# A graph kernel: the dense first rows beside the sort's gather, the dense third-layer rows beside the mean's gathers

## The chip, the cores and the metric

The program runs on one core of a Trainium2 chip. The metric is the device time of one execution in microseconds (us), the median of several. All tensors are float32; N = 100,000 nodes, E = 50,000 edges, 64 features.

## The reference, cut to what matters

Four graph layers run one after the other; each takes node rows of 64 features, adds a layer's output and normalises each row.

```python
x = layernorm(x + mean_layer(x, edge_weight1, src, dst))         # rows x1
x = layernorm(x + gated_layer(x, two gated convolutions))        # rows x2
x = layernorm(x + attention_layer(x, edge_attr_16))              # rows x3
x = layernorm(x + weighted_mean_layer(x, edge_weight))           # the output
```

A node that no edge enters gets nothing from the sums over edges, so its row in each layer is a function of its own row alone. The kernel computes these values densely for all nodes, in 98 chunks of 1024 rows: x1, then h1 = relu of one product of x1 (the first gated convolution without edges), then z, the x2 row without edges (a second product of h1, relu, plus x1, normalised), then the x3 row without edges (a product, a softplus, a product, two normalisations). Rows of nodes that edges do enter are computed from the sorted edges and put over the dense ones afterwards by scatters.

## The kernel before, in words

The program is a chain of phases with a barrier between each two of them (class `Phase`). Within a phase each engine has its own list of instructions, written out by hand in order; semaphores join the lists, and what stands behind a wait in a list waits too. The phases that the change touches are these.

`sort_edges` (tag ka) sorts the 50,000 edges by target with a merge network on VectorE and TensorE. Then comes the payload gather: for each of 98 blocks of 512 edges, GpSimd issues four indirect DMAs (128 rows each) into `two`, ScalarE copies (`put_first`, `index`), VectorE chooses one of two rows (three small instructions), and the SP queue stores `out_row` to `edges`. TensorE has nothing to do in this part. `segments` (tag fl) follows and computes flags per edge; it is not touched.

`mean_runs` (tag ma) has again 98 steps. Each step does one block of edges: GpSimd issues eight indirect DMAs into `ends` (four rows sets for source, four for target), ScalarE scales them (`pay`), TensorE transposes (`turn`), VectorE runs a scan, TensorE multiplies (`mix`), and a row is normalised and stored to `x1_run`. The same step does one chunk of dense first rows: load `xn`, transpose (`first_turns`), copy, product (`one_node.multiply`), add the bias (`n_add`), square, reduce, root, scale: x1. Then `widen` and a store to `x1_tab`; `h_turns`, `h_copy`, `h_hide`, `h_relu`, `h_rows`, `h_keep` and a store to `h1_tab`; `z_multiply`, `z_add` (bias, relu, plus x1, centring), `z_squares`, `z_reduce`, `z_scale` and a store to `x2_tab`.

`spread_mean` (tag mb) sorts the edges a second time, by source, while GpSimd already scatters the runs of `x1_run` into `x1_tab` (per block one small copy `put_i` and four indirect DMAs). After the sort 98 steps run: in each one chunk of the dense third-layer rows (class `LoneRows`: transpose, product, softplus on ScalarE in three passes, product, two normalisations, eight scaled copies in `finish`), in every second one a group of the small network on edge features (class `EdgeMlp`: transpose, copy, product, five ScalarE passes, one VectorE pass, product, 49 groups), and one more scatter block, until all 98 are out. SP issues the loads of the runs 29 blocks ahead, then waits for the sort (`net.shift_codes`), then goes on step by step.

In all these phases buffers are double: a gather into block n+2 waits until block n has been transposed or chosen.

Of the kernel before, what the change touches and what calls it, by code (L numbers as in the profile page):

```python
# [620 lines left out]
def sort_edges(nc, a, st):  # L621
# [5 lines left out]
    with Phase(nc, "ka") as ph:  # L627
# [12 lines left out]
        gathered, stored = ([ph.sem(f"{n}{s}") for s in (0, 1)] for n in ("gathered", "stored"))  # L640
        block = ph.ctx.enter_context(nc.Block())
# [6 lines left out]
        def _(sp):  # L648
# [19 lines left out]
            def step(n, i, s, first, last):  # L668
                sp.wait_ge(chosen, n + 1)
                hold(sp, ph.passed)  # L670
                sp.dma_start(st["edges"][bass.ds(n * BLOCK, BLOCK)].rearrange("(t p) w -> p t w", p=P), out_row[s][:]
                             ).then_inc(stored[s], 16)

            over_pairs(sp, BLOCKS, step)
# [4 lines left out]
        def _(pool):  # L679
            nc.gpsimd.iota(slot_i[:].rearrange("p (t two) -> p t two", two=2), pattern=[[1, PAIRS], [0, 2]], base=0,  # L680
                           channel_multiplier=PAIRS).then_inc(drawn, 1)
            net.draw()
            pool.wait_ge(rows_out, 16)
# [17 lines left out]
        def _(dve):  # L701
# [12 lines left out]
            net.unpack(dve)  # L714

            def step(n, i, s, first, last):
# [13 lines left out]
            over_pairs(dve, BLOCKS, step)  # L730

        @block.scalar
        def _(act):
            act.wait_ge(dst_loaded, n_loads)
# [10 lines left out]
            def index(n, i, s):  # L745
                if not fresh(n):
                    act.wait_ge(gathered[s], 64 * i)
                nc.scalar.activation(pair_i[s][:], pair_of[:, bass.ds(n * G, G)], ACT.Copy).then_inc(indexed, 1)  # L748

            def put_first(n, i, s):  # L750
                act.wait_ge(gathered[s], 64 * (i + 1))
                if not fresh(n):
                    act.wait_ge(stored[s], 16 * i)
                nc.scalar.activation(out_row[s][:], two[s][:, :, 0:ROW], ACT.Copy).then_inc(first_put, 1)

            def step(n, i, s, first, last):
                put_first(n, i, s)
                if there(n + 2, BLOCKS):
                    index(*ahead(n, i, s, 2))

            act.wait_ge(kept, 1)
            for s in (0, 1):
                index(s, 0, s)
            over_pairs(act, BLOCKS, step)

        @block.tensor
        def _(pe):
            net.turn(pe)
            for k, (sheet, arr, ready) in enumerate(SHEETS):
                net.turn_sheet(pe, bank[2 + k], sheet, ready).then_inc(sheets, 1)  # L770

# [307 lines left out]
def mean_runs(nc, a, st):  # L1079
# [3 lines left out]
    with Phase(nc, "ma") as ph:  # L1083
# [7 lines left out]
        xn = [ph.sb(f"xn{s}", [P, R, D]) for s in (0, 1)]  # L1091
        first_square = ph.sb("first_square", [P, R, D])
        first_var, first_root, first_rstd = (ph.sb(n, [P, R]) for n in ("first_var", "first_root", "first_rstd"))
        row_i, wide = ph.sb("row_i", [P, CHUNKS, R], I32), [ph.sb(f"wide{s}", [P, R, D + 2]) for s in (0, 1)]
        one_node = NodeStage(nc, ph, st, "n1")
        h_t, h_rows_t, h_out = ph.sb("h_t", [P, BLOCK]), ph.sb("h_rows_t", [P, BLOCK]), [
            ph.sb(f"h_out{s}", [P, R, D]) for s in (0, 1)]
        z, z_out = ([ph.sb(f"{n}{s}", [P, R, D]) for s in (0, 1)] for n in ("z", "z_out"))
        z_square = ph.sb("z_square", [P, R, D])
        z_total, z_centre, z_var, z_root, z_rstd = (ph.sb(f"z_{n}", [P, R]) for n in (  # L1100
            "total", "centre", "var", "root", "rstd"))
        (indexed, paid, turned, copied, scanned, mixed, added, squared, reduced, rooted, finished, chain, n_squared,
         n_reduced, n_rooted, n_chain, drawn, widened, labelled, h_turned, h_copied, hidden, softened, h_back, h_kept,
         z_done, z_added, z_used, z_centred, z_squared, z_reduced, z_rooted, z_finished, z_chain) = ph.sems(
             "indexed paid turned copied scanned mixed added squared reduced rooted finished chain n_squared n_reduced "
             "n_rooted n_chain drawn widened labelled h_turned h_copied hidden softened h_back h_kept z_done z_added "
             "z_used z_centred z_squared z_reduced z_rooted z_finished z_chain")
        gathered, same_in, stored, x_in, wide_stored, h_stored, z_stored = (
            [ph.sem(f"{n}{s}") for s in (0, 1)] for n in (
                "gathered", "same_in", "stored", "x_in", "wide_stored", "h_stored", "z_stored"))  # L1110
        block = ph.ctx.enter_context(nc.Block())
        turn_b, mix_b = bank[0:2], bank[2]
        first_turn, first_out, h_turn, h_bank, z_bank = bank[3:8]

        @block.sync
        def _(sp):
# [7 lines left out]
            def load_x(n, i, s):  # L1124
                if not fresh(n):
                    sp.wait_ge(one_node.turned, n - 1)
                    hold(sp, ph.passed)
                sp.dma_start(flat(xn[s][:]), table_rows(x, first_node(st, n))).then_inc(x_in[s], 16)

# [5 lines left out]
            def store_wide(n, i, s):  # L1135
                sp.wait_ge(widened, n + 1)
                if not there(n + 1, CHUNKS):
                    sp.wait_ge(wide_stored[0], 16 * (i + 1))
                hold(sp, ph.passed)
                sp.dma_start(table_rows(st["x1_tab"], first_node(st, n)), flat(wide[s][:])).then_inc(wide_stored[s], 16)  # L1140

            def store_h(n, i, s):
                sp.wait_ge(h_kept, n + 1)
                if not there(n + 1, CHUNKS):
                    sp.wait_ge(h_stored[0], 16 * (i + 1))
                hold(sp, ph.passed)
                sp.dma_start(table_rows(st["h1_tab"], first_node(st, n) + st["RUN"]), flat(h_out[s][:])
                             ).then_inc(h_stored[s], 16)

            def store_z(n, i, s):  # L1150
                sp.wait_ge(z_finished, n + 1)
                if not there(n + 1, CHUNKS):
                    sp.wait_ge(z_stored[0], 16 * (i + 1))
                hold(sp, ph.passed)
                sp.dma_start(table_rows(st["x2_tab"], first_node(st, n) + st["RUN"]), flat(z_out[s][:])
                             ).then_inc(z_stored[s], 16)

            def step(n, i, s, first, last):
                if there(n + 2, BLOCKS):
                    load_x(*ahead(n, i, s, 2))  # L1160
                    load_same(*ahead(n, i, s, 2))
                store_wide(n, i, s)
                if not fresh(n, 1):
                    store(n - 1, i + s - 1, 1 - s)
                if not fresh(n):
                    store_z(n - 2, i - 1, s)
                store_h(n, i, s)

            for s in (0, 1):
                load_x(s, 0, s)  # L1170
                load_same(s, 0, s)
            over_pairs(sp, BLOCKS, step, head=4)
            store(BLOCKS - 1, BLOCKS // 2 - 1, 1)
            for s in (0, 1):
# [2841 lines left out]
```

## Time and profile before

| | us |
|---|---|
| median of three runs | 7669.8 (7656.56 to 7670.99) |
| the profiled execution | 7662.69 |
| its span, first to last instruction | 7661.0 |
| busy in the span: TensorE | 3942.0 (51%) |
| VectorE | 5262.3 (69%) |
| ScalarE | 3849.5 (50%) |
| GpSimd | 5131.8 (67%) |

Times in the profile are in us from the start of the span. PE is TensorE, PEld its weight loads, DVE VectorE, ACT ScalarE, POOL GpSimd, SPq the queue of SyncE. L12 is line 12 of the kernel. No engine is busy all the time: the phases have different limits, so each has to be read alone. The phases that matter here lie at 232 to 733 (payload gather of ka), 804 to 1896 (ma) and 1899 to 2889 (mb); all that comes after 2889 is not touched.

### The profile page before, as it was taken

To read this page: it belongs to the slowest core of one execution; us is meant where nothing else is said; L and a number is where in the kernel's file an instruction comes from. 1 tells how busy PE (TensorE), PEld (TensorE's weight loads), DVE (VectorE), ACT (ScalarE), POOL (GpSimd) and SP (SyncE) were. 2 spreads that over 40 slices of the span, in tenths; PEclk is the share of its full clock that TensorE was granted. 3 is DMA by queue.
4 is the path that set the end of the run, shared out by engine and by line. 5 is a ranking of instruction groups with operands and counts; after the bars stand their busy time and mean duration, and the time that the engine had idled before them with its cause. 6 is when DMAs were issued, how large, how long until landed. Compare 5 with 4: busy or idle time off the path is not lost. (4 is left out here: it accounts for less than half of the span.)

```text
span 7661.0 us, 107330 instructions
## 1 busy us (share of the span) xinstructions
PE 3942.0 (51%) x17071; PEld 2808.2 (37%) x17071; DVE 5262.3 (69%) x10055; ACT 3849.5 (50%) x10108; POOL 5131.8 (67%) x5069
## 2 busy tenths in 40 slices
PE   1000577676155555666675666566666588622222
PEld 1000455554033433444444444233333366422222
DVE  5211788888589986776887888677777688633333
ACT  0000466665089993226886666566666555411110
POOL 0576677775677617776765777577777666677777
PEclk9999888887577776666667777676666799855555
DMA  1112344444144434444554555222122399622222
GB/s 45 19 24 43 105 142 149 146 145 126 44 126 128 132 104 107 115 114 120 135 133 123 141 138 139 66 55 55 55 55 56 100 278 274 199 61 62 58 58 54
DMA packets 955526, 810.37 MB, mean 106 GB/s; under 512 B 540412, under 2 KB 688108, under 8 KB 955094
## 3 DMA queue, kind: packets, MB, share of 16 engines
q1 hardware_dynamic: 798648, 628.74, 27.0%
q0 software_dynamic: 156800, 180.84, 11.1%
q14 instruction: 60, 0.49, 0.0%
q8 instruction: 18, 0.29, 0.0%
HBM read 525.56 MB, written 294.03 MB: 107 GB/s over the span
## 5 line engine op out<-in xcount | busy, mean ns | idle before, releaser
L1007 POOL DMA_INDIRECT ka_two<-pairs,ka_pair_i x392 | 371.2, 947 | 284.0 <-ACT ka_pair_i L748 161.2
L1007 POOL DMA_INDIRECT ab_two<-att_rows,ab_pair_i x392 | 399.6, 1019 | 227.2 <-issue 179.3
L3071 POOL DMA_INDIRECT x_tab<-ab_out,ab_put_i x392 | 458.9, 1171 | 135.8 <-issue 135.8
L1618 POOL DMA_INDIRECT x_tab<-mb_run,mb_put_i x392 | 400.8, 1023 | 206.0 <-issue 95.4
L1007 POOL DMA_INDIRECT ga_ends<-x_tab,ga_src_i x392 | 437.0, 1115 | 139.6 <-issue 106.1
L1007 POOL DMA_INDIRECT gb_ends<-h_tab,gb_src_i x392 | 403.1, 1028 | 175.2 <-issue 109.1
L1007 POOL DMA_INDIRECT aa_ends<-x_tab,aa_src_i x392 | 386.6, 986 | 189.9 <-issue 102.5
L1007 POOL DMA_INDIRECT sa_ends<-x_tab,sa_src_i x392 | 380.1, 970 | 189.0 <-issue 115.5
L1007 POOL DMA_INDIRECT ma_ends<-in_x,ma_dst_i x392 | 413.3, 1054 | 119.6 <-issue 113.8
L3959 PE MATMUL bank<-ident,sb_pay 128*65 128x128 f32 x392 | 109.4, 434 | 741.0 <-DVE sb_pay L3846 741.0
L1007 POOL DMA_INDIRECT ma_ends<-in_x,ma_src_i x392 | 391.3, 998 | 135.2 <-issue 126.3
L3814 POOL DMA_INDIRECT out<-sb_out,sb_put_i x392 | 392.6, 1001 | 122.4 <-issue 121.2
L1007 POOL DMA_INDIRECT sb_ends<-h_tab,sb_src_i x392 | 377.4, 963 | 140.1 <-issue 118.8
L3959 PEld LDWEIGHTS bank<-ident,sb_pay 128*65 128x65 f32 x392 | 70.5, 220 | 759.5 <-DVE sb_pay L3846 759.5
L3841 DVE TENSOR_TENSOR sb_weighed<-sb_ends,coef 128x512 f32<-128x512 f32 x98 | 67.9, 693 | 403.8 <-DMA sb_ends<-h_tab,sb_src_i 403.8
L3933 ACT ACTIVATE sb_root<-sb_var,eps 128x4 f32<-128x4 f32 x98 | 29.1, 297 | 607.8 <-DVE sb_var L3871 607.8
L2976 PE MATMUL bank<-w_att,aa_ends_t 128*128 128x196 f32 x784 | 216.6, 436 | 205.8 <-ACT aa_ends_t L2905 199.2
L721 DVE TENSOR_TENSOR ka_second<-ka_two,ka_key_of 128x4 f32<-128x4 f32 x98 | 16.7, 170 | 409.0 <-DMA ka_two<-pairs,ka_pair_i 409.0
L3399 PE MATMUL bank<-w_out,ab_soft 64*128 64x64 f32 x784 | 150.9, 352 | 253.6 <-DVE ab_soft L3160 253.6
L3389 PE MATMUL bank<-ab_both,w_join 128*64 128x512 f32 x196 | 192.9, 1088 | 170.3 <-DVE ab_both L3152 170.3
L2976 PEld LDWEIGHTS bank<-w_att,aa_ends_t 128*128 128x128 f32 x784 | 178.3, 252 | 262.0 <-ACT aa_ends_t L2905 232.6
L949 PE MATMUL bank<-ident,fl_key 98*98 98x98 f32 x2 | 0.6, 386 | 523.0 <-DVE fl_key L838 523.0
(609 smaller groups left out, 16230.5 us busy)
## 6 DMA issues: line engine op xcount, KB each, us to landing
att_rows<-aa_term SPq DMA_DIRECT2D x98, 268.0 KB
x_tab<-ma_wide SPq DMA_DIRECT2D x98, 264.0 KB
ma_xn<-in_x SPq DMA_DIRECT2D x98, 256.0 KB
h_tab<-ma_h_out SPq DMA_DIRECT2D x98, 256.0 KB, 2.5
x_tab<-ma_z_out SPq DMA_DIRECT2D x98, 256.0 KB, 2.4
mb_l_x<-x_tab SPq DMA_DIRECT2D x98, 256.0 KB, 2.8
mb_l_res<-x_tab SPq DMA_DIRECT2D x98, 256.0 KB, 2.9
x_tab<-mb_l_out SPq DMA_DIRECT2D x98, 256.0 KB, 2.1
```

What stands on the lines that cost most here:

```text
L721: v.tensor_tensor(second[s][:], two[s][:, :, 0], key_of[:, cols], ALU.not_equal).then_inc(marked, 1)
L949: return nc.tensor.transpose(out, sheet[:, c:c + 1].broadcast_to([B, B]), ident[0:B, 0:B])
L1007: nc.gpsimd.indirect_dma_start(dst, None, table, bass.IndirectOffsetOnAxis(ap=index[:, q:q + 1], axis=0)).then_inc(sem, 16)
L1618: nc.gpsimd.indirect_dma_start(st["x1_tab"], bass.IndirectOffsetOnAxis(ap=put_i[s][:, q:q + 1], axis=0), run[s][:, q, :], None, bounds_che ...
L2976: ins = nc.tensor.matmul(qkv_b[q // 2][:, q % 2 * QW:(q % 2 + 1) * QW], ends_t[s][:, q * P:(q + 1) * P], st["w_att"][:], start=True, stop= ...
L3071: nc.gpsimd.indirect_dma_start(st["x3_tab"], bass.IndirectOffsetOnAxis(ap=put_i[s][:, q:q + 1], axis=0), out[s][:, q, :], None, bounds_che ...
L3389: nc.tensor.matmul(join_b[0:D, :], st["w_join"][:], both[t.s][:], start=True, stop=True).then_inc(joined, 1)
L3399: ins = nc.tensor.matmul(out_b[:, q * D:(q + 1) * D], soft[:, q * P:(q + 1) * P], st["w_out"][0:D, 0:D], start=True, stop=True)
L3814: nc.gpsimd.indirect_dma_start(dest, bass.IndirectOffsetOnAxis(ap=put_i[s][:, q:q + 1], axis=0), out[s][:, q, :], None, bounds_check=N - 1 ...
L3841: nc.vector.tensor_tensor(weighed[:], ends[s][:], coefficients(st, n), ALU.mult).then_inc(weighing, 1)
L3933: nc.scalar.activation(root[:], var[:], ACT.Sqrt, scale=1.0 / D, bias=st["eps"][:]).then_inc(rooted, 1)
L3959: ins = nc.tensor.transpose(turn_b[s][0:K, q * P:(q + 1) * P], pay[s][:, q, :], ident[:])
```

## The change

- A new class `FirstNodes` holds the whole chain of dense first rows (x1, h1, z) and its stores. Its steps run in the payload gather of `sort_edges` instead of in `mean_runs`. Two additions of a bias on VectorE become products on TensorE: after each product of a 128x128 slice a second matmul adds `once` times a bias matrix into the same bank.
- `LoneRows` (dense third-layer rows) moves from `spread_mean` to `mean_runs`. Its addition `move`, which GpSimd did, becomes `move_here` on VectorE. The roots of the edge rows in `mean_runs` are taken as exp(-0.5 ln) on ScalarE, since the softplus needs that table of functions; the reciprocal on VectorE goes.
- `spread_mean` keeps the sort, the scatter (now a plain loop of 98 blocks) and `EdgeMlp`. SP loads 36 runs ahead before it waits for the sort, 29 before.

```diff
@@ sort_edges @@
+        nodes = FirstNodes(nc, ph, st, a["x"], (bank[5], bank[2:4], bank[4], bank[6], bank[7]))
...
+            def step(t):                                  # SP
+                nodes.load(sp, t.ahead(2))
+                nodes.store_wide(sp, t)
+                nodes.store_z(sp, t.ahead(-2))
+                store(t)
+                nodes.store_h(sp, t)
...
+            def step(t):                                  # VectorE
+                nodes.reduce(dve, t)
+                nodes.z_reduce(dve, t.ahead(-2))
+                nodes.scale(dve, t)
+                nodes.z_scale(dve, t.ahead(-2))
+                choose(t)
+                nodes.z_add(dve, t.ahead(-1))
...
+            def step(t):                                  # ScalarE
+                nodes.copy(act, t.ahead(1))
+                nodes.take_root(act, t)
+                nodes.z_take_root(act, t.ahead(-2))
+                put_first(t)
+                index(t.ahead(2))
+                nodes.h_copy(act, t)
+                nodes.widen(act, t)
+                nodes.h_relu(act, t)
+                nodes.squares(act, t.ahead(1))
+                nodes.h_keep(act, t)
+                nodes.z_squares(act, t.ahead(-1))
...
+            def step(t):                                  # TensorE
+                nodes.turn(pe, t.ahead(1))
+                nodes.multiply(pe, t.ahead(1))
+                nodes.h_turns(pe, t)
+                nodes.h_hide(pe, t)
+                nodes.h_rows(pe, t)
+                nodes.z_multiply(pe, t)
@@ FirstNodes @@
+    def four_products(self, out, rows_t, weight, bias):
+        for r in range(4):
+            o = slice(r * P, (r + 1) * P)
+            self.nc.tensor.matmul(out[:, o], rows_t[:, o], weight, start=True, stop=False)
+            ins = self.nc.tensor.matmul(out[:, o], self.once[:], bias[:], start=False, stop=True)
+        return ins
...
+    def multiply(self, pe, t):
...
+        pe.wait_ge(self.copied, t.n + 1)
...
+    def h_hide(self, pe, t):
...
+        pe.wait_ge(self.h_copied, t.n + 1)
...
+    def h_rows(self, pe, t):
...
+        pe.wait_ge(self.softened, t.n + 1)
@@ mean_runs @@
+            def step(t):                                  # VectorE
+                lone.sum_first(dve, t)
+                at(reduce, t.ahead(-1))
+                lone.soften(dve, t.ahead(2))
+                lone.norm(dve, t)
+                at(add, t)
+                at(scale, t.ahead(-1))
+                lone.add(dve, t.ahead(1))
+                at(scan, t.ahead(1))
+                lone.move_here(dve, t.ahead(1))
+                lone.sum_second(dve, t)
...
+            def step(t):                                  # ScalarE
+                lone.root_second(act, t.ahead(-1))
+                lone.root_first(act, t)
+                at(take_root, t.ahead(-1))
+                lone.finish(act, t.ahead(-1))
+                at(label, t)
+                at(pay, t.ahead(1))
+                at(index, t.ahead(3))
+                at(copy, t.ahead(1))
+                lone.log_part(act, t.ahead(3))
+                at(squares, t)
+                lone.square_second(act, t)
+                lone.square_first(act, t.ahead(1))
+                lone.copy(act, t.ahead(5))
...
+            def step(t):                                  # TensorE
+                lone.multiply(pe, t.ahead(1))
+                at(mix, t)
+                lone.turn(pe, t.ahead(5))
+                at(turn, t.ahead(1))
+                lone.join(pe, t.ahead(4))
@@ spread_mean @@
             def step(t):                                  # SP
-                lone.store(sp, t.ahead(-1))
-                lone.load(sp, t.ahead(7))
-                lone.load_res(sp, t.ahead(2))
+                mlp.load_attr(sp, t.n, t.i, t.s, t.fresh(2), last(t))
                 load(t.ahead(EARLY))
 
             EARLY = 36
-            for n in range(EARLY - 7):
+            for n in range(EARLY):
                 load(At(n, n // 2, n % 2, 2))
...
-            def step(t):                                  # GpSimd
-                lone.move(pool, t.ahead(1))
-                scatter(t.ahead(EARLY))
...
+            over_ring(pool, BLOCKS, scatter, 2, 0, 2)
```

## Rows read from the trace of the kernel before

**Rows 1.** Busy time by stage: PE, PEld, DVE, ACT, POOL; clock, DMA share, GB/s.
```profile
230.00:732.00 502.00, 0.32 (x2) 0.02 (x1) 57.41 (x294) 36.43 (x197) 371.15 (x392) 1.00 0.19 24
806.00:1890.00 1084.00, 767.32 (x4116) 595.42 (x4116) 888.61 (x1757) 672.69 (x1957) 804.51 (x784) 0.80 0.45 143
2100.00:2630.00 530.00, 271.00 (x1221) 202.93 (x1220) 472.02 (x742) 477.01 (x1349) 397.82 (x403) 0.71 0.44 131
```

**Rows 2.** Tile ka_two: duration ns min/median/max, first and last start us.
```profile
L1007 POOL DMA_INDIRECT ka_two<-pairs,ka_pair_i x392: 942/947/1152, 232.1 to 726.7; - x196
```

**Rows 3.** Mean phase: the same for tile ma_ends; then waits of POOL: total, times, longest.
```profile
L1007 POOL DMA_INDIRECT ma_ends<-in_x,ma_dst_i x392: 943/947/1466, 811.9 to 1864.0; - x196
...
POOL ma_ends L1007 <- issue: 240.1, 739, 3.3
```

**Rows 4.** Timeline, PE at the high clock: start us, us, instruction, idle before it.
```profile
1299.81 1.13 PE L1503 MATMUL bank<-ma_h_rows_t,w_pair 128*128 128x512 f32 x2 [0.69 <-ACT ma_h_rows_t L1397]
1301.72 0.66 PE L1508 MATMUL bank<-ident,ma_h_t 128*128 128x128 f32 x4 [0.78 <-ACT ma_h_t L1404]
1302.21 1.12 PE L1515 MATMUL bank<-w_pair,ma_h_t 128*128 128x128 f32 x8
1303.17 0.60 PE L1036 MATMUL bank<-ident,ma_xn 128*128 128x128 f32 x4
...
6303.74 0.60 PE L1036 MATMUL bank<-ident,sa_xn 128*128 128x128 f32 x4
6305.03 1.12 PE L3701 MATMUL bank<-sa_n_rows_t,w_sage 128*128 128x512 f32 x2 [0.69 <-ACT sa_n_rows_t L3643]
```

**Rows 5.** Timeline, PE at the low clock, one step later in the mean phase.
```profile
1308.72 1.06 PE L1495 MATMUL bank<-ident,ma_n_out 128*128 128x128 f32 x4
1310.47 2.07 PE L1503 MATMUL bank<-ma_h_rows_t,w_pair 128*128 128x512 f32 x2 [0.69 <-ACT ma_h_rows_t L1397]
1313.32 1.11 PE L1508 MATMUL bank<-ident,ma_h_t 128*128 128x128 f32 x4 [0.78 <-ACT ma_h_t L1404]
1314.23 1.91 PE L1515 MATMUL bank<-w_pair,ma_h_t 128*128 128x128 f32 x8
```

**Rows 6.** Busy time by stretch, as in Rows 1: a later phase (sa), then the mean phase.
```profile
6300.00:6320.00 20.00, 17.34 (x114) 13.42 (x114) 18.45 (x31) 11.90 (x30) 14.22 (x15) 1.00 0.91 284
1050.00:1070.00 20.00, 12.93 (x86) 9.91 (x87) 18.67 (x38) 14.24 (x43) 15.31 (x16) 1.00 0.50 157
```

**Rows 7.** Groups of instructions, 830 to 1860: xcount, busy us, mean ns.
```profile
L1284 DVE TENSOR_REDUCE ma_z_var<-ma_z_square 128x8 f32<-128x512 f32 x94 | 64.5, 686 | 32.2 <-ACT ma_z_square L1416 26.2
```

**Rows 8.** Timeline of POOL in the second sort: starts of two scatter blocks.
```profile
2073.57 0.20 POOL L1613 COPY mb_put_i<-tail_put 128x4 int32<-128x4 int32 x1
...
2079.49 0.21 POOL L1613 COPY mb_put_i<-tail_put 128x4 int32<-128x4 int32 x1
```

**Rows 9.** Tile mb_run; then timeline: POOL's wait for the first load behind the sort.
```profile
L1618 POOL DMA_INDIRECT x_tab<-mb_run,mb_put_i x392: 967/982/1309, 1919.1 to 2638.0; - x196
...
2102.89 0.98 POOL L1618 DMA_INDIRECT x_tab<-mb_run,mb_put_i  x1 [3.23 <-DMA mb_run<-x_run]
```

**Rows 10.** Timeline, pieces of one EdgeMlp group at the low clock.
```profile
2859.26 0.42 PE L1838 MATMUL bank<-ident,mb_attr 128*128 128x128 f32 x1
...
2860.32 1.22 PE L1848 MATMUL bank<-mb_mlp_attr_t,mb_mlp_w 128*128 128x128 f32 x4 [0.63 <-ACT mb_mlp_attr_t L1814]
...
2866.67 0.60 ACT L1820 ACTIVATE mb_mlp_z<-bank,mb_mlp_b 128x128 f32<-128x128 f32 x2
...
2869.74 1.22 PE L1856 MATMUL bank<-mb_mlp_w,mb_mlp_soft 128*128 128x128 f32 x4 [6.50 <-DVE mb_mlp_soft L1799]
```

**Rows 11.** Timeline: a GpSimd issue that starts just behind a VectorE instruction.
```profile
1311.85 0.69 DVE L1275 SCALAR_TENSOR_TENSOR ma_z<-ma_z,ma_n_out 128x512 f32<-128x512 f32 x1
1311.92 1.45 POOL L1007 DMA_INDIRECT ma_ends<-in_x,ma_dst_i  x1 [0.30 <-issue]
```

**Rows 12.** Tile ga_ends: the first load of the phase behind mb.
```profile
L1896 SPq DMA_DIRECT2D ga_ends<-x_run x98: 572/580/658, 2889.3 to 3432.3; - x98
```

More of the change, by code:

```diff
@@ L714, in _, with choose @@
             net.unpack(dve)
-            def step(n, i, s, first, last):
+            nodes.begin(dve)
+            def choose(t):
+                if not t.inside(BLOCKS):
+                    return
+                n, i, s = t.n, t.i, t.s
                 cols = bass.ds(n * G, G)
@@ L1150, in store_z @@
[L1150 to L1174, printed above, removed]
-                store_z(CHUNKS - 2 + s, CHUNKS // 2 - 1, s)
+            def step(t):
+                lone.store(sp, t.ahead(-1))
+                lone.load(sp, t.ahead(7))
+                lone.load_res(sp, t.ahead(2))
+                at(load_same, t.ahead(2))
+                at(store, t.ahead(-1))
@@ L1236, in scale @@
                     dve.wait_ge(stored[s], 16 * i)
-                steps.then(nc.vector.reciprocal(rstd[:], root[:]))
                 hold(dve, ph.passed)
@@ L1484, in mix @@
                 ins.then_inc(mixed, 1)
-            def first_turns(n, i, s):
-                one_node.turn(pe, n, s, xn[s], first_turn, (x_in[s], 16 * (i + 1)))
-            def h_turns(n, s):
-                pe.wait_ge(one_node.finished, n + 1)
-                if not fresh(n, 1):
-                    pe.wait_ge(h_copied, n)
-                for r in range(4):
-                    ins = nc.tensor.transpose(h_turn[:, r * P:(r + 1) * P], flat(one_node.out[s][:, 2 * r:2 * r + 2, :]),
-                                              ident[:])
-                ins.then_inc(h_turned, 1)
@@ L1499, in h_hide @@
-            def h_hide(n):
-                pe.wait_ge(h_copied, n + 1)
-                if not fresh(n, 1):
-                    pe.wait_ge(h_kept, n)
-                nc.tensor.matmul(h_bank[:], st["w_pair"][1][:], h_rows_t[:], start=True, stop=True).then_inc(hidden, 1)
-            def h_rows(n):
-                pe.wait_ge(softened, n + 1)
-                for r in range(4):
-                    ins = nc.tensor.transpose(h_bank[:, r * P:(r + 1) * P], h_t[:, r * P:(r + 1) * P], ident[:])
-                ins.then_inc(h_back, 1)
@@ L1511, in z_multiply @@
-            def z_multiply(n):
-                if not fresh(n, 1):
-                    pe.wait_ge(z_added, n)
-                for r in range(4):
-                    ins = nc.tensor.matmul(z_bank[:, r * P:(r + 1) * P], h_t[:, r * P:(r + 1) * P], st["w_pair"][2][:],
-                                           start=True, stop=True)
-                ins.then_inc(z_done, 1)
-            def step(n, i, s, first, last):
-                more = there(n + 1, BLOCKS)
-                if more:
-                    first_turns(*ahead(n, i, s, 1))
-                mix(n, i, s)
-                if more:
-                    one_node.multiply(pe, n + 1, first_out, st["w_pair"][0][:])
-                    turn(*ahead(n, i, s, 1))
-                h_turns(n, s)
-                h_hide(n)
-                h_rows(n)
-                z_multiply(n)
@@ L2565, in move, with move_here @@
         self.nc.gpsimd.tensor_tensor(res[:], res[:], over_rows(self.st["rows"][:, self.st["B_LNB"], :]), ALU.add
+                                     ).then_inc(self.moved, 1)
+    def move_here(self, dve, t):
+        if not t.inside(self.count):
+            return
+        dve.wait_ge(self.res_in[t.slot(2)], 16 * (t.use(2) + 1))
+        res = self.res[t.slot(2)]
+        self.nc.vector.tensor_tensor(res[:], res[:], over_rows(self.st["rows"][:, self.st["B_LNB"], :]), ALU.add
                                      ).then_inc(self.moved, 1)
```

574 lines of the change are left out of this document (296 added, 278 removed).

## The prediction

> **What bounds the kernel now.** The phases are closed off by barriers, so I read each for itself. First the busy time by stage [rows 1]: in the payload gather of the first sort only GpSimd works (371.15 of 502 us), in the mean phase VectorE (888.61 of 1084) and GpSimd (804.51) are the fullest, in the second half of mb ScalarE (477.01 of 530) and VectorE (472.02).
>
> Then the gathers. In the sort the 98 blocks run from 232.1 to 726.7, 5.1 us each: four issues of 0.947 us with the gaps between them [rows 2]. In the mean phase the last of 784 issues starts at 1864.0, the first row of the span that I count from is 806: about 10.8 us a step. GpSimd's waits there are 240.1 us of "issue" over 739 gaps [rows 3], 0.32 us a gap, and with 804.51 us of work that fills the phase: **GpSimd never waits for data, it is the bound of the mean phase**. At the shortest, eight issues of 0.947 + 0.30 us make 10.0 us. In mb the scatter alone goes at 5.92 us a block [rows 8]; behind the sort the last 69 of the 98 blocks take from 2102.89 to 2638.0 [rows 9], 7.8 us each, because each step also carries a chunk of third-layer rows, whose ScalarE work fills the time.
>
> So three stages, each with 98 steps: 5.1, 10.8 and, behind the sort, about 7.8 us. The change moves the dense first rows from the second to the first, and the third-layer rows from the third to the second. What each stage becomes decides.
>
> **Part 1: payload gather plus dense first rows.** Here TensorE's list is a ring with no slack in it. Per step it holds `turn(t+1)`, `multiply(t+1)`, `h_turns(t)`, `h_hide(t)`, `h_rows(t)`, `z_multiply(t)`, and `multiply`, `h_hide` and `h_rows` each wait for a ScalarE pass over what TensorE wrote just before. In the mean phase `mix` and the edge blocks' `turn` filled such waits; they stay behind. I take distances from start to start at the high clock: four transposes, the copy, the next product: 6303.74 to 6305.03, 1.29 us, of which 0.69 idle. It comes twice (`turn` to `multiply`, `h_turns` to `h_hide`), 2.58. `h_hide` to `h_rows`: 1299.81 to 1301.72, 1.91 (0.78 idle). `h_rows` to the z product: 0.49. The z product, four slices in eight passes: 1302.21 to 1303.17, 0.96 [rows 4]. The change gives each of the two products a second one of the same shape for the bias, so each becomes 16 passes: 1.92, twice 3.84. Sum: 2.58 + 1.91 + 0.49 + 3.84 = **8.8 us**, say 8.9 with the small gaps. Between bounds: the trace has no product of this kind with a constant stationary operand, so the bias passes cost from 0.6 (as four transposes) to 0.96 us each set; I take the equal shape, 0.96. They can't cost below nothing, since they are instructions added to the list that sets the pace.
>
> At the low clock the same ring is 2 x 1.75 (1308.72 to 1310.47) + 2.85 (to 1313.32) + 0.91 (to 1314.23) + 2 x 3.5 (twice 1.91, less the overlap) [rows 5], about 14.3 us. The granted clock was 0.80 over the mean phase [rows 1], 1.00 in a stretch of it with TensorE 65% busy and 1.00 in a later phase with 87% [rows 6]. The ring is 6.7 busy of 8.9 us, 76%, between the two and nearer to the later phase in its idle times (single waits of 0.7 us). I take the low clock for a tenth of the time: 1 / (0.9/8.9 + 0.1/14.3) = 9.25, **9.3 us a step**.
>
> The others are covered. VectorE: seven instructions of 512 columns at 0.686 [rows 7] are 4.8 us, the choosing 57.41/98 = 0.6 [rows 1], five small ones at most 1: 6.4. ScalarE stays below the 6.9 + 0.4 us a step that it spends today in the two phases together [rows 1]. GpSimd needs 5.1. SP issues five DMAs a step, and its list waits only for work of the same step. The moved transfers are some 1.1 MB a step, 120 GB/s at 9.3 us with the gather's; the mean phase carries 143 with its DMA engines 45% busy [rows 1]. Had they no room, a load of a chunk that comes late would add its wait to the ring, which has nothing to hide it; the double buffer gives it a step's time. `h_turns(t)` waits for VectorE's `scale(t)`, whose root stands behind `copy(t+1)` on ScalarE, and by the same distances comes 0.8 us before it is needed.
>
> So the stage lasts 98 x 9.3 = 911 us in place of 98 x 5.1 = 500, and ends with the z chain of the last chunk, some 8 us longer than choosing a row: **+420**.
>
> **Part 2: the mean phase.** GpSimd keeps its eight issues a block. VectorE loses nine instructions of 512 columns and gets nine (two sums of squares, softening, scaling, adding the residual, mean, centring, adding a bias, weighing) plus `move_here`: about 9.7 us a step with the edge work, against 9.1 busy now. ScalarE does the third-layer rows, at most 477.01/530 of 7.8 us, 7.0 with the small network in it [rows 1], and the edges' passes, which I put (an estimate) at 2.9 of the 6.9 us that it works in a step today: 9.0 to 9.9. Both stay under GpSimd's 10.8, so the pace stays. The price is in GpSimd's own issues: one that started 0.07 us behind a VectorE instruction with both inputs in SBUF took 1.45 us instead of 0.95 [rows 11]. The mean issue is 804.51/784 = 1.026, so 0.63 us a step goes that way with about five such instructions; the new list has about seven: +0.25 us a step, **+25 us**. Bounds: if none of these delays came, 10.0 us a step, -80; if VectorE or ScalarE, at 90% of the pace, lose step now and then, +80. The ends of the phase about cancel.
>
> The Trainium skill has this as a rule: SBUF — State Buffer, section "Who interferes with whom", says that VectorE and GpSimd share a pair of ports, that two SBUF inputs on VectorE bring the contest about, and that who comes first holds it. Row and rule agree in kind; by the rule alone, which gives no rate, the term would be about the same.
>
> **Part 3: mb.** The scatter now sets its pace: first issue 1919.1 [rows 9], 98 blocks of 5.92 [rows 8], and one stall of some 7 us where the loads behind the sort's wait come late (the 3.23 us wait is part of it [rows 9], the rest I estimate from two late blocks; SP now loads 36 runs first, so the stall comes 41 us later but no longer lasts). It ends near 1919 + 580 + 9 = 2508. But **the small network can't end with it**. SP's step t loads group t/2 of the network and then run t+36, which waits for scatter block t+34. So the network lags: at step 62, the first without a run to load, SP is at about 2500, and 17 of 49 groups are still to come. A group is one chain: transpose to first product 1.06 us, that product 1.22, z to the second product 3.07 (2866.67 to 2869.74), that product 1.22 [rows 10], 6.7 with what other work lay between, 5.7 without. 17 x 5.7 = 97 us, so the next phase begins near 2606 instead of 2889.3 [rows 12]: **-283**. Bounds: 4.5 us a group at the high clock, -303; 8 us if the load of a group's 64-byte pieces sets the pace (no row shows its landing), -244.
>
> **Sum.** +420 + 25 - 283 = +162. The profiled execution of before took 7662.7, so 7825; it lies 7 us under the median of 7669.8, so I predict **7832 us**.
>
> **The rivals.** (a) *The clock swings as in the mean phase.* With 0.80 granted, two fifths of the time at the low level, the ring is 1 / (0.6/8.9 + 0.4/14.3) = 10.5 us, +117: 7949. For it: the ring has three idle times a step; against it: the later phase has one of 0.69 us in each step [rows 4] and holds 1.00 [rows 6]. The Trainium skill speaks for it, TensorE: Matmul & The Clock Gate, section "A second HAM failure mode: psum-queue depth-cycling": short idle times between groups of matmuls are enough for the clock to swing between its levels. The row of the later phase does not bear it out.
> (b) *The ring doesn't set the pace.* If weight loads and bias passes slip into the waits, so that TensorE needs under 7.6 us a step, the moved work is cheaper than what mb saves; at VectorE's 6.4 us the stage takes 627 and the time is 7832 - 284 = 7548, faster. It decides at 7.6 us: 98 x 1.7 = 167 us below my 9.3. Against it: five of the six pieces are start-to-start distances that already hold all overlap.
> (c) *The mean phase loses GpSimd's pace.* VectorE at 9.7 and ScalarE at up to 9.9 wait for each other, the step becomes 11.9: +80, 7912.
> (d) *Even.* The step is 7.5 to 7.8 us, 7670 within 0.2%.
>
> **How the numbers follow.** Forecast 0.58, (a) 0.16, (b) 0.07, (c) 0.15, (d) 0.04. The forecast's own range is 7770 to 7890: ring at 8.9 with the high clock throughout (-39), group at 4.5 or 8 us (-20, +39). The range that should hold the time 8 times in 10 takes in the lower bound of the mean phase in part and rival (a) with the slow groups: 7745 to 7985. Faster by over 0.2% 0.07, within 0.2% 0.04, slower 0.89; 0.2% is about what a measurement of this kernel can tell from no change.
>
> **What would show it.** In the changed profile: the payload gather lasts about 920 us with TensorE's waits on ScalarE copies at its ends (three a step of 0.7 us), GpSimd half idle there; a step of 9.3 us, and the granted clock above 0.9. GpSimd in the mean phase has still almost only "issue" waits. In mb GpSimd ends near 600 us after its first scatter and the network's chain runs alone for about 100 us. A ring step under 7.6 us, or a mean step above 12, would make the prediction wrong.

## The result, and the profile after

The changed kernel takes 7728.3 us (median of 5, 7711.47 to 7749.44), the kernel before 7669.12 (median of 5): a ratio of 1.0084, 95% interval 1.0064 to 1.0104. It is slower, as predicted, but by 59 us and not by 162: the time lies below the range of 7745 to 7985. The profiled execution took 7728.27 us, its span is 7726.4, 65.4 longer than before.

Each phase begins with ScalarE's load of a table of functions, so three rows of each timeline cut the span. Of the changed kernel (start us, us, instruction, idle before it):

```profile
1095.86 1.28 ACT L979 ACT_TABLE_LOAD   x1 [4.53 <-PEq L230]
...
1166.06 1.28 ACT L1260 ACT_TABLE_LOAD   x1 [2.33 <-PEq L230]
...
2236.84 1.28 ACT L1468 ACT_TABLE_LOAD   x1 [3.74 <-PEq L230]
```

The same three of the kernel before:

```profile
733.52 1.28 ACT L926 ACT_TABLE_LOAD   x1 [4.21 <-PEq L230]
...
804.41 1.28 ACT L1328 ACT_TABLE_LOAD   x1 [2.34 <-PEq L230]
...
1898.62 1.28 ACT L1678 ACT_TABLE_LOAD   x1 [4.35 <-PEq L230]
```

With the first payload gather (232.1 before [rows 2], 232.2 after) and the first load of the phase behind mb (2889.3 [rows 12] and 2953.7, below) they give:

| us | before | after | difference | forecast |
|---|---|---|---|---|
| payload gather to the end of ka | 501.4 | 863.7 | +362.3 | +420 |
| fl, not touched | 70.9 | 70.2 | -0.7 | 0 |
| mean phase | 1094.2 | 1070.8 | -23.4 | +25 |
| mb | 990.7 | 716.9 | -273.8 | -283 |
| all behind it, not touched | 4771.7 | 4772.7 | +1.0 | 0 |

So nearly the whole miss lies in two rows, the payload gather (58 us) and the mean phase (48 us); mb was right to 9 us.

**Payload gather.** Busy time of the changed kernel in that stretch, columns as in [rows 1]:

```profile
240.00:1070.00 830.00, 620.47 (x4395) 495.76 (x4394) 559.88 (x1234) 453.37 (x1145) 389.80 (x385) 1.00 0.48 135
```

Its tile `ka_two` (duration ns min/median/max, first and last start; below, who waited for VectorE's choosing: us, times), which answers to [rows 2]:

```profile
L1060 POOL DMA_INDIRECT ka_two<-pairs,ka_pair_i x392: 939/945/1243, 232.2 to 1070.6; - x196
...
  POOL ka_two L1060: 346.3, 95
```

The 97 distances from 232.2 to 1070.6 are 8.64 us each (5.1 before), GpSimd waits 346.3 us for VectorE's choosing, and the granted clock is 1.00 in the whole stretch, though TensorE is busy only 75% of it. Its ring, from one `turn` to the next (timeline of PE; rows of the bias passes left out):

```profile
905.63 0.60 PE L2501 MATMUL bank<-ident,ka_f_xn 128*128 128x128 f32 x4
906.92 0.49 PE L2507 MATMUL bank<-w_pair,ka_f_rows_t 128*128 128x128 f32 x2 [0.69 <-ACT ka_f_rows_t L2422]
...
908.81 0.60 PE L2501 MATMUL bank<-ident,ka_f_x 128*128 128x128 f32 x4
910.09 1.13 PE L2542 MATMUL bank<-ka_f_h_rows_t,w_pair 128*128 128x512 f32 x2 [0.69 <-ACT ka_f_h_rows_t L2462]
912.00 0.66 PE L2501 MATMUL bank<-ident,ka_f_h_t 128*128 128x128 f32 x4 [0.78 <-ACT ka_f_h_t L2471]
912.49 0.39 PE L2507 MATMUL bank<-w_pair,ka_f_h_t 128*128 128x128 f32 x2
...
914.28 0.38 PE L2501 MATMUL bank<-ident,ka_f_xn 128*128 128x128 f32 x2
```

The pieces are 1.29, 1.89, 1.28, 1.91, 0.49 and 1.79 us: the three waits of 0.69, 0.69 and 0.78 that the distances of [rows 4] held, and two product sets of 16 passes.

**Mean phase.** Groups of GpSimd instructions from 1180 to 2200 us of the changed kernel, then from 830 to 1850 of the kernel before (xcount | busy us, mean ns | idle before):

```profile
L1060 POOL DMA_INDIRECT ma_ends<-in_x,ma_dst_i x383 | 390.2, 1019 | 116.7 <-issue 116.4 <-PE bank L1328 0.3
L1060 POOL DMA_INDIRECT ma_ends<-in_x,ma_src_i x384 | 386.6, 1007 | 127.7 <-issue 109.7 <-PE bank L1328 16.2 <-ACT ma_dst_i L1052 1.8
```

```profile
L1007 POOL DMA_INDIRECT ma_ends<-in_x,ma_dst_i x376 | 398.1, 1059 | 114.7 <-issue 108.9 <-ACT ma_dst_i L999 3.4 <-PE bank L1472 2.4
L1007 POOL DMA_INDIRECT ma_ends<-in_x,ma_src_i x378 | 377.6, 999 | 130.0 <-issue 122.7 <-ACT ma_dst_i L999 6.1 <-PE bank L1472 1.2
```

GpSimd still waits for little but "issue", and its mean issue has become shorter, 1.013 us in place of 1.029. The tile `ma_ends` in the changed kernel, which answers to [rows 3]:

```profile
L1060 POOL DMA_INDIRECT ma_ends<-in_x,ma_dst_i x392: 940/946/1449, 1177.6 to 2214.8; - x196
```

From the first to the last of these starts it is 10.69 us a step, before 10.85 (811.9 to 1864.0 [rows 3]). The eight other runs below that leave this phase as it is take 10.69 to 10.75 us a step in it. The granted clock is 0.70 from 1180 to 2200 us, 0.80 before [rows 1], and the phase is shorter all the same: TensorE does not set its pace.

**mb.** Tile `mb_run`, and the first load of the next phase from tile `ga_ends`, answering to [rows 9] and [rows 12]:

```profile
L1422 POOL DMA_INDIRECT x_tab<-mb_run,mb_put_i x392: 973/978/1477, 2259.3 to 2862.0; - x196
...
L1670 SPq DMA_DIRECT2D ga_ends<-x_run x98: 569/580/1112, 2953.7 to 3480.5; - x98
```

Two groups of the small network behind the last scatter, each at its transpose (timeline):

```profile
2940.76 0.42 PE L1612 MATMUL bank<-ident,mb_attr 128*128 128x128 f32 x1
...
2946.39 0.42 PE L1612 MATMUL bank<-ident,mb_attr 128*128 128x128 f32 x1
```

The scatter takes 602.7 us, and then the network runs alone for 92 us, 5.63 us a group.

### The profile page after: what moved, and what is told of

Same layout as the page of the kernel before. It is cut to its first block and busy times, and to the rows that moved or that the text cites. A ratio compares the mean times of both kernels' runs of the same rounds, so it can differ in the third digit from the quotient of the medians.

```text
span 7726.4 us, 110657 instructions
## 1 busy us (share of the span) xinstructions
PE 4169.4 (54%) x18639; PEld 2991.4 (39%) x18639; DVE 5134.2 (66%) x9866; ACT 3858.9 (50%) x10206; POOL 4963.6 (64%) x4971
## 3 DMA queue, kind: packets, MB, share of 16 engines
q0 software_dynamic: 156800, 180.84, 11.8%
## 5 line engine op out<-in xcount | busy, mean ns | idle before, releaser
L1060 POOL DMA_INDIRECT ka_two<-pairs,ka_pair_i x392 | 397.0, 1013 | 600.8 <-DVE ka_out_row L745 346.3
L1328 PE MATMUL bank<-ident,ma_ends 128*128 128x128 f32 x392 | 108.1, 430 | 475.2 <-ACT ma_ends L1271 475.2
L3458 PEld LDWEIGHTS bank<-w_out,ab_soft 64*128 64x128 f32 x784 | 134.8, 256 | 328.7 <-DVE ab_soft L3219 328.7
```

What stands on the lines that cost most here:

```text
L1060: nc.gpsimd.indirect_dma_start(dst, None, table, bass.IndirectOffsetOnAxis(ap=index[:, q:q + 1], axis=0)).then_inc(sem, 16)
L1328: ins = nc.tensor.transpose(turn_b[s][:, q * P:(q + 1) * P], ends[s][:, q, :], ident[:])
L3458: ins = nc.tensor.matmul(out_b[:, q * D:(q + 1) * D], soft[:, q * P:(q + 1) * P], st["w_out"][0:D, 0:D], start=True, stop=True)
```

## Experiments

**1. The ring and its bias passes.** `no_bias` leaves the second matmul of each pair out, and with it the biases of x1 and z.

```diff
-            self.nc.tensor.matmul(out[:, o], rows_t[:, o], weight, start=True, stop=False)
-            ins = self.nc.tensor.matmul(out[:, o], self.once[:], bias[:], start=False, stop=True)
+            ins = self.nc.tensor.matmul(out[:, o], rows_t[:, o], weight, start=True, stop=True)
```

> The changed kernel without the two bias products per chunk (the biases of x1 and z are left out of what is computed). Theory 1, TensorE's list is a ring and sets the pace of the payload gather: a product set takes 1.89 and 1.79 us there with bias passes and 0.96 without, so the step falls from 8.65 to 6.9 us, 98 x 1.75 = 170 us less, about 7560 us; TensorE is then busy some 68% of the time. Theory 2, the clock falls when TensorE has less to do, as in the mean phase of before (71% busy, 0.80): two fifths of the time at the low level, a step near 8.2 us, about 7685 us. Theory 3, VectorE's list with its waits on ScalarE is a second ring just below: a step near 7.6 us, about 7625 us.

Measured: 7584.2 us, 0.9894 of the kernel before (0.9878 to 0.9911); 7.12 us a step, clock 1.00. Nearest to theory 1. Its tile `ka_two`, then its two product sets with the transposes behind each (timeline of PE):

```profile
L1060 POOL DMA_INDIRECT ka_two<-pairs,ka_pair_i x392: 938/944/1243, 232.4 to 923.0; - x196
...
501.23 1.06 PE L2507 MATMUL bank<-w_pair,ka_f_h_t 128*128 128x128 f32 x8
502.12 0.60 PE L2501 MATMUL bank<-ident,ka_f_xn 128*128 128x128 f32 x4
503.41 1.16 PE L2507 MATMUL bank<-w_pair,ka_f_rows_t 128*128 128x128 f32 x8 [0.69 <-ACT ka_f_rows_t L2422]
504.56 0.66 PE L2501 MATMUL bank<-ident,ka_f_x 128*128 128x128 f32 x4
```

The bias passes of both sets are worth 1.52 us a step and not 1.75, most of all because the product set of x1, which starts behind a wait, takes 1.15 us without them and not 0.96; the set of z takes 0.89. VectorE is busy 163.7 of 200 us (400 to 600), and TensorE's three waits on ScalarE are still there, as the bracket shows for one.

**2. Filling the waits.** `interleaved` only reorders the lists, with some steps a chunk earlier or later (VectorE's, ScalarE's and SP's lists follow TensorE's, which is shown):

```diff
-                nodes.turn(pe, t.ahead(1))
-                nodes.multiply(pe, t.ahead(1))
                 nodes.h_turns(pe, t)
+                nodes.turn(pe, t.ahead(2))
                 nodes.h_hide(pe, t)
+                nodes.multiply(pe, t.ahead(2))
                 nodes.h_rows(pe, t)
                 nodes.z_multiply(pe, t)
```

> The changed kernel with the lists of the payload gather in another order: TensorE does the transposes of chunk t, those of chunk t+2, the hidden product of t, the first product of t+2, then the rest of t, so that each of its three waits on a ScalarE pass has other work in it; nothing is added or left out. Theory 1, the waits of the ring (0.69 + 0.69 + 0.78 us a step) are the part that can go: TensorE needs 6.3 to 6.5 us a step, VectorE 6.5 with its small gaps; a step of 6.5 to 6.8 us in place of 8.65, 180 to 210 us less, 7520 to 7550 us, below the kernel before. Theory 2, moving the waits only moves them to VectorE and ScalarE, whose lists then wait for each other: a step of 7.5 us or more, 7615 us or above.

Measured: 7496.2 us, 0.9778 of the kernel before (0.9762 to 0.9795). Its stretch from 400 to 600 us:

```profile
400.00:600.00 200.00, 192.00 (x1473) 169.27 (x1472) 178.16 (x416) 146.07 (x384) 123.96 (x129) 1.00 0.65 188
```

All waits of PE in it (total us, times, longest):

```profile
PE bank L2553 <- ACT ka_f_h_rows_t L2473: 8.0, 32, 0.3
```

And its tile `ka_two`:

```profile
L1071 POOL DMA_INDIRECT ka_two<-pairs,ka_pair_i x392: 938/944/1445, 234.3 to 844.0; - x196
```

One wait of 0.25 us a step is left of three, and TensorE is busy 192 of 200 us. The step is 6.29 us, 228 us less over 97 steps, and the time falls by 232. Theory 1, and even below it: I had put VectorE's list at 6.5 us a step, it is 178.16/32 = 5.6 busy. That the stage was TensorE's ring, and that its waits were the part to remove, is shown by this run.

**3. The clock.** Three kernels lengthen the ring's waits with ScalarE passes into spare tiles, and change nothing else: `copies_twice` does each of the three passes twice and `copies_thrice` three times, `long_wait` repeats one of them five times. One of the three edits of `copies_twice`:

```diff
+        self.nc.scalar.activation(self.spare[0][:], self.turn_b[:], ACT.Copy)
         self.nc.scalar.activation(self.rows_t[:], self.turn_b[:], ACT.Copy).then_inc(self.copied, 1)
```

> The changed kernel with each of the three ScalarE passes that TensorE's ring waits for done twice (the first time into a spare tile), so that the three waits of 0.69, 0.69 and 0.78 us become about 1.3, 1.3 and 1.5 us and TensorE is busy 62% of a step instead of 75%. Theory 1, the granted clock holds in this regular ring: it stays at 1.00 and the step is 8.65 + 1.9 = 10.5 us, some 185 us more, about 7910 us. Theory 2, longer idle times are what lets the clock swing in the mean phase (0.80 at 71% busy, 0.70 at 55%): the granted clock of the stage falls to 0.7 to 0.85 and the step is 12 us or more, 8050 us or above.

> The changed kernel with each of the three ScalarE passes that the ring waits for done three times: three waits of about 1.8 to 2.1 us each, TensorE busy 55% of a step as in the mean phase, but no wait over 2.2 us. Theory 1, the length of one wait decides: the clock stays near 1.00, the step is 8.65 + 2 x 1.6 = 11.85 us, about 8040 us. Theory 2, the busy share decides (0.70 at 55% in the mean phase of the changed kernel): the clock falls to 0.7 to 0.85 and the step is 13 us or more, 8150 us or above.

> The changed kernel with five more relu passes on ScalarE (into spare tiles) ahead of the one that TensorE waits for: the three waits of a ring step are 0.69, 0.69 and about 4.2 us in place of 0.78, TensorE is busy 54% of a step. Theory 1, the granted clock fell in the mean phase because TensorE stands idle there for 3 to 6 us at a time, not because it is busy a small share: the granted clock of the payload gather falls to 0.7 to 0.85 and the step is 13 us or more, 8150 us or above. Theory 2, neither matters in this stage: the clock stays at 1.00, the step is 8.65 + 3.45 = 12.1 us, about 8065 us.

Measured (one execution each): 7881.4, 8184.0 and 8215.1 us. Tile `ka_two` of the three, from which the steps are:

```profile
L1060 POOL DMA_INDIRECT ka_two<-pairs,ka_pair_i x392: 938/944/1242, 232.3 to 1225.5; - x196
```

```profile
L1060 POOL DMA_INDIRECT ka_two<-pairs,ka_pair_i x392: 938/944/1240, 232.3 to 1524.8; - x196
```

```profile
L1060 POOL DMA_INDIRECT ka_two<-pairs,ka_pair_i x392: 938/944/1243, 232.3 to 1542.3; - x196
```

The stretch from 400 to 600 us of the changed kernel, then of the three in this order (the clock is the last but two):

```profile
400.00:600.00 200.00, 149.64 (x1063) 119.70 (x1062) 135.84 (x300) 109.18 (x277) 93.55 (x93) 1.00 0.48 136
```

```profile
400.00:600.00 200.00, 126.27 (x893) 100.47 (x892) 115.95 (x257) 122.76 (x292) 79.15 (x79) 1.00 0.41 114
```

```profile
400.00:600.00 200.00, 120.42 (x686) 99.53 (x686) 87.67 (x195) 116.76 (x269) 58.92 (x59) 0.86 0.31 88
```

```profile
400.00:600.00 200.00, 124.56 (x673) 105.02 (x672) 87.15 (x193) 112.06 (x251) 58.20 (x58) 0.76 0.31 87
```

And the waits of each in that stage, from the timelines of `copies_twice`, `copies_thrice` and `long_wait` (the last wait of a ring step in each):

```profile
507.61 0.66 PE L2506 MATMUL bank<-ident,ka_f_h_t 128*128 128x128 f32 x4 [1.36 <-ACT ka_f_h_t L2476]
```

```profile
503.49 0.66 PE L2510 MATMUL bank<-ident,ka_f_h_t 128*128 128x128 f32 x4 [1.94 <-ACT ka_f_h_t L2480]
```

```profile
505.24 1.11 PE L2512 MATMUL bank<-ident,ka_f_h_t 128*128 128x128 f32 x4 [3.67 <-ACT ka_f_h_t L2482]
```

With waits of 1.2, 1.2 and 1.4 us the clock is still 1.00 (0.99 from 240 to 700 us) and the step grows by the waits alone, from 8.64 to 10.24 us: theory 1. With 1.7, 1.7 and 1.9 us it is 0.86, and the step 13.3 us where the waits alone would make 11.8: my theory 1 for `copies_thrice`, that only the length of a single wait matters, falls. Step and time came as its theory 2 gave them, which does not show its cause. With 0.7, 0.7 and 3.7 us, in sum about the same idle time, the clock is 0.76, and the step 13.5 where the waits alone would make 11.5: as theory 1 gave it, though `copies_thrice` lost the clock without such a long wait. So the clock can be lost in this stage too, but not by the waits that the change has, nor by waits of 1.2 to 1.4 us. Which feature of the idle time decides (its sum, its longest piece, its pattern) these runs don't tell apart.

**4. The mean phase.** `no_lone` leaves the dense third-layer rows out (each chunk is loaded once and stored again, nothing is computed of it); `no_res` leaves out one addition of a bias, `move_here`; `move_back` gives that addition back to GpSimd. Cut from the last two:

```diff
@@ no_res and move_back, VectorE's step @@
-                lone.move_here(dve, t.ahead(1))
@@ move_back, GpSimd's step @@
                 if there(n + 2, BLOCKS):
                     rows_of(n + 2, s)
+                lone.move(pool, At(n, i, s, 2).ahead(1))
```

> The changed kernel with the third-layer rows left out of the mean phase (each chunk is only loaded and stored again, so those rows are not computed); the mean phase does its edge blocks alone. Theory 1, GpSimd's eight issues set the pace and the dense rows cost only the delays of single issues: these go, the step falls from 10.69 to about 10.05 us, 60 us less, about 7665 us, and GpSimd's waits stay 'issue'. Theory 2, VectorE and ScalarE held the step back: without them it falls under 9.9 us, 7650 us or below. Theory 3, the dense rows cost nothing: 7728 us.

> The changed kernel without the addition move_here in the mean phase (the bias of the second normalisation is left out of what is computed). Of the GpSimd issues over 1.1 us in a stretch of 700 us, 42 of 89 started within this VectorE addition. Theory 1, each such instruction delays the issues that fall due while it runs: without it 0.23 us a step goes, 98 x 0.23 = 22 us, the mean phase lasts some 1050 us instead of 1072, about 7706 us. Theory 2, the issues then fall into the next addition of the list and are as late: the phase lasts 1072 us, 7728 us.

> The changed kernel with the addition on the third-layer rows given back to GpSimd (one instruction of 128x512 a step in the mean phase, 1.28 us where the kernel before has it in mb, with about 0.3 us to the next issue) instead of VectorE. Theory 1, GpSimd's list is what the mean phase lasts: 1.28 + 0.3 - 0.23 (the delays of its issues by the VectorE addition, which go) = 1.35 us a step more, 98 x 1.35 = 130 us, about 7860 us. Theory 2, GpSimd has slack under VectorE's and ScalarE's 9 us a step: less than 40 us more, 7770 us or below.

Measured (one execution each): 7660.4, 7706.5 and 7897.3 us. Tile `ma_ends` of `no_lone`, of `no_res`, and of `move_back`:

```profile
L1060 POOL DMA_INDIRECT ma_ends<-in_x,ma_dst_i x392: 940/944/1072, 1174.3 to 2159.6; - x196
```

```profile
L1060 POOL DMA_INDIRECT ma_ends<-in_x,ma_dst_i x392: 940/944/1443, 1178.2 to 2193.4; - x196
```

```profile
L1060 POOL DMA_INDIRECT ma_ends<-in_x,ma_dst_i x392: 940/946/1458, 1177.6 to 2374.3; - x196
```

Alone, the edge blocks take 10.16 us a step, with no issue of the target rows above 1.072 us: GpSimd's floor, 0.53 us below the changed kernel's 10.69. Without the one VectorE addition a step takes 10.47, 0.23 less, as expected, and the time is 22 us lower. The 22 us alone would prove little, as the five times of the changed kernel lie up to 38 us apart; the step does, as it lies 0.23 to 0.28 below the nine runs with the addition (10.69 to 10.75). That the 0.23 came to the hundredth is in part luck. This is how such an issue looks in the changed kernel (timeline of DVE and POOL, two steps of the same phase):

```profile
1602.33 0.69 DVE L2624 TENSOR_TENSOR ma_l_res<-ma_l_res,rows 128x512 f32<-128x512 f32 x1
1602.41 1.43 POOL L1060 DMA_INDIRECT ma_ends<-in_x,ma_dst_i  x1 [0.30 <-issue]
...
1612.88 0.94 POOL L1060 DMA_INDIRECT ma_ends<-in_x,ma_dst_i  x1 [0.30 <-issue]
1612.93 0.69 DVE L2624 TENSOR_TENSOR ma_l_res<-ma_l_res,rows 128x512 f32<-128x512 f32 x1
```

The issue that starts 0.08 us behind the addition takes 1.43 us, the one that starts 0.05 us ahead of it 0.94. `move_back` costs 1.64 us a step (12.34), 169 us in all, where 1.35 and 130 were expected: theory 1 (GpSimd's list is what the phase lasts), with something on top. Its timeline shows what:

```profile
1599.49 1.27 POOL L2616 TENSOR_TENSOR ma_l_res<-ma_l_res,rows 128x512 f32<-128x512 f32 x1
1600.86 0.69 DVE L2761 TENSOR_TENSOR ma_l_y<-ma_l_weighed,ma_l_res 128x512 f32<-128x512 f32 x1 [3.44 <-issue]
1600.93 1.46 POOL L1060 DMA_INDIRECT ma_ends<-in_x,ma_src_i  x1 [0.16 <-issue]
```

VectorE's next addition waits for GpSimd's sum, so it starts each time just ahead of GpSimd's next issue and delays it (from 1400 to 2100 us all 57 issues that start within this addition take more than 1.1 us, 1.46 in the mean): the semaphore brings the two together in every step, where otherwise chance does in some.

**5. The tail of mb.** `attr_queue` issues the loads of the small network from ScalarE's queue:

```diff
-                mlp.load_attr(sp, t.n, t.i, t.s, t.fresh(2), last(t))
...
                 mlp.scalar(act, t.i, t.s, t.fresh(2))
+                mlp.load_attr(act, t.n, t.i, t.s, t.fresh(2), last(t))
```

> The changed kernel with the loads of the small network's groups issued from ScalarE's queue, right behind the copy of the group before, instead of from SP's list, where they stand between the loads of the runs. Theory 1, the network trails the scatter only because its loads are held up in SP's list: it runs at its own 5.6 us a group during the scatter, is done before GpSimd, and the 88 us behind the last scatter go: 7640 to 7650 us. Theory 2, the network can't keep 5.6 us a group beside the scatter (its 64-byte pieces queue behind the scatter's rows): a tail of 30 us or more stays, 7670 us or above.

Measured: 7646.3 us, 0.9967 of the kernel before (0.9957 to 0.9977). Its scatter and the first load of the next phase:

```profile
L1421 POOL DMA_INDIRECT x_tab<-mb_run,mb_put_i x392: 973/977/1478, 2263.9 to 2863.0; - x196
...
L1670 SPq DMA_DIRECT2D ga_ends<-x_run x98: 572/577/823, 2870.9 to 3397.1; - x98
```

8 us lie between them in place of 92: theory 1, the network was late only because its loads stood in SP's list.

**6. Together.** `both` joins the edits of 2 and 5; `both_put` also lets GpSimd copy the indices of a scatter block one block ahead (with four tiles `put_i` in place of two).

```diff
+                nxt = t.ahead(1)
+                if nxt.inside(BLOCKS):
+                    nc.gpsimd.tensor_copy(put_i[nxt.slot(4)][:], st["tail_put"][:, bass.ds(nxt.n * G, G)]
+                                          ).then_inc(placed, 1)
...
-                nc.gpsimd.tensor_copy(put_i[s][:], st["tail_put"][:, bass.ds(t.n * G, G)]).then_inc(placed, 1)
```

> The changed kernel with the interleaved lists of the payload gather and the small network's loads on ScalarE's queue. The two are in phases with a barrier between them, so the gains add: 232 us below the changed kernel by the one, 82 by the other, 7728 - 314 = 7414 us, about 0.967 of the kernel before. If they shared a limit, 7440 us or above.

> As the run before, and in mb GpSimd makes the indices of a scatter block (put_i, now four tiles) one block ahead, so that the block's first issue no longer stands 0.9 us behind its copy. The scatter sets the pace of mb: 98 x 0.9 = 88 us less, about 7326 us. If the transfers of the scatter or the network then set the pace, less than 40 us of it come, 7375 us or above.

Measured: 7412.0 us, 0.9665 of the kernel before (0.9651 to 0.9678), and 7338.2 us, 0.9573 (0.956 to 0.9586). The first two gains add (316 us for 232 + 82). Of the third, 74 of 88 us come. GpSimd's group of scatter issues, with its waits at the end of the line, in `both`:

```profile
L1432 POOL DMA_INDIRECT x_tab<-mb_run,mb_put_i x392 | 389.4, 993 | 208.2 <-issue 95.5 <-POOL mb_put_i L1427 89.8 <-DMA mb_run<-x_run 22.8
```

and in `both_put`:

```profile
L1435 POOL DMA_INDIRECT x_tab<-mb_run,mb_put_i x392 | 388.7, 992 | 134.6 <-issue 106.0 <-DMA mb_run<-x_run 26.7 <-DMA x_tab<-mb_run,mb_put_i 1.8
```

The 89.8 us of waiting for the copy are gone; some "issue" and loads came in their place.

## Why the prediction was right in sign and wrong in size

- **Part 1, the mechanism: right.** TensorE's ring sets the pace, with the three waits on ScalarE as long as [rows 4] gave them; filling them takes 232 us away (`interleaved`). Five of the six pieces agree within 0.03 us.
- **Part 1, the step that failed: "I take the low clock for a tenth of the time".** The granted clock was 1.00 from 240 to 1070 us. I had set the ring between the mean phase and a later phase, by rows in which TensorE stands idle in other ways than here, and called what lies between a tenth. `copies_twice` shows how far off that was: with every wait 1.7 times as long the clock still held. This took the step from 8.9 to 9.3: 39 us too much.
- **Part 1, the sum at the high clock.** 8.9 was 8.64: the sets of 16 passes are 1.89 and 1.79 and not 1.92, and the allowance for small gaps had no object. 25 us too much. The end of the phase was 10 us longer than I took it: 25.3 us from the last gather to the next phase, before 6.8, so 18 and not 8. The rest of the 58 is rounding.
- **Part 2, the second step that failed: "+0.25 us a step".** That GpSimd stays the bound was right (`no_lone`, `move_back`), and so was the delay of a single issue. But I scaled its cost by the number of VectorE instructions with two inputs in SBUF, five to seven. The number itself was one too high: the timelines show five instructions a step of 256 columns or more with both tensor inputs in SBUF before and six after. And the cost goes by how often an issue falls due just inside one: in stretches of 700 us (1100 to 1800 before, 1400 to 2100 after) I count 100 of 515 issues above 1.1 us before and 89 of 526 after. All of these started while such an instruction ran; of the 344 and 396 issues that started beside none of them, many beside a reduction or an addition out of a PSUM bank, none took over 0.96 us. Instead of +25 us the steps gave 97 x 0.16 = 15 us back (10 to 15 by the nine runs with this phase). And the ends of the phase did not cancel: from the last gather to the next phase 22.0 us, before 34.6, while the start is 4 us longer (its first target gather comes 11.5 us after the table load, before 7.5). In all 48 us, inside the bounds of -80 and +80 that I had written down, but on the side that I had not taken. The price per instruction, in turn, is real: one addition less is 22 us less.
- **Part 3: right.** -273.8 for -283. The scatter took 602.7 us where I had 589 (6.1 us a block; the distance in [rows 8] is one of the shorter), the tail 92 us for 97. `attr_queue` shows the cause that the prediction gave.
- **The rivals.** (a), the clock, is ruled out by the 1.00, and by `copies_twice` with room to spare. The section "A second HAM failure mode: psum-queue depth-cycling" of the Trainium skill's TensorE: Matmul & The Clock Gate, which spoke for it, has frequent short idle times swing the clock; three of 0.69 to 0.78 us in each step did not here, three of 1.7 to 1.9 us did (0.86). (b), a ring that does not bind, is ruled out by the step of 8.64 us, which falls when TensorE's list loses work (`no_bias`) or waits (`interleaved`) and grows by just what its waits grow (`copies_twice`); but its time of 7548, ahead of the kernel before, is about what a reordered list gives. (c) is ruled out by [rows 3]'s counterpart: still almost only "issue". Its opposite came, in small. (d), no change, is ruled out by the interval, 1.0064 to 1.0104.
- **The range.** It reached 87 us below the forecast, as "the lower bound of the mean phase in part"; the ring at the high clock throughout was priced at -39 in the forecast's own range, but the two were not added. Both came, 58 and 48 us, with the ring's pieces on top of the clock.

## What to carry to other kernels

Work moved beside an idle resource costs what the moved list lasts, waits included: give it a list in which each wait on another engine has work of a neighbouring chunk behind it, and check that loads of one consumer don't stand in a queue behind those of a later one; here these two edits turned a change that lost 59 us into one that gains 259. Delays between two engines that collide go by how often they meet, not by how many instructions could; a semaphore between them can make them meet in every step. And a clock term wants a row in which a list of this kind loses the clock; without one it is a rival, not a term of the sum.

## What the runs showed of the hardware

- TensorE kept the granted clock (1.00, the level of 2.4 GHz) over 830 us with three waits of 0.69 to 0.78 us in each 8.64, and with three of 1.2 to 1.4 in each 10.24 (`copies_twice`, 0.99 over 460 us); the mean granted clock was 0.86 with three of 1.7 to 1.9 us a step (`copies_thrice`), and 0.76 with two of 0.7 and one of 3.7 (`long_wait`).
- A second matmul into the same 128x128 slice costs a set of eight passes 0.90 us behind running work (1.79 us with it, 0.89 in `no_bias`) and 0.74 where the set starts behind a wait (1.89 and 1.15).
- A GpSimd indirect DMA issue takes 0.94 us ahead of a VectorE addition with both inputs in SBUF, and 1.43 to 1.46 if it starts 0.07 to 0.08 us behind it. In the two stretches of 700 us no issue that started beside any other VectorE instruction (a reduction, an addition out of a PSUM bank) took over 0.96.
